# Four graph layers on one core: VectorE's additions taken in turns with its weighting and compares, the next chunk's scores last

### Which function is being tuned?

```python
# layer 0; scores of both ends, weight, sum at the target
s = leaky_relu(scores_src[src] + scores_trg[trg], negative_slope=0.2)
exp_s = jnp.exp(s - jnp.max(s))
denom = segment_sum(exp_s, trg)
out = segment_sum(proj[src] * (exp_s / (denom[trg] + 1e-16))[:, :, None], trg)
# layer 1, twice: unweighted
msg_sum = segment_sum(x[src], dst)
# layer 2, eight heads and then one: summed at src
e = jnp.exp(-leaky_relu(s_src[src] + s_dst[dst], 0.2))
h_prime = segment_sum(e[:, None] * h[dst], src)
# layer 3
alpha = leaky_relu(a_s[src] + a_d[dst], 0.2)
ex = jnp.exp(alpha - amax[dst])
agg = segment_sum((ex / denom[dst])[:, :, None] * h[src], dst)
```

### What does the change do?

In a weighted phase VectorE now starts a chunk with one addition and then takes a weighting and an addition in turns; after these come `turned`, the first step of the next chunk's scores, the one-hots, a piece of the node step and the rest of the scores. In an unweighted phase it is one addition, the one-hots, one addition, a piece of the node step, and then the compares of the slot build with the last two additions between them. Additions keep their order and their waits, and so does all that the other engines do.

```diff
@@ -251,11 +251,12 @@
         m.at["nodes"] += 1
         m.at["nodes_stored"] += 32
 
-    def make_columns(self, dve, q, u):
+    def make_columns(self, dve, q, u, between):
         m = self.m
 
         dve.wait_ge(m.cols_used, self.c0 + q - 1)
         for k in range(CG):
+            next(between, None)
             last = make_tiles(dve, m, m.edge[1], self.tiles[:, u % 2, k, :], self.at_tile, q * CG + k)
         last.then_inc(m.cols_built, 1)
 
@@ -1132,7 +1133,9 @@
                     return dve.tensor_tensor(r, r, wide(w.rearrange("p (h w) -> p h w", w=1), [P, heads, hw]), ALU.mult)
 
                 def add_sums(n, u, blocks):
+
                     for q in range(GC):
+                        yield
                         k = GC * n + q
                         dve.wait_ge(m.summed, g0 + k + 1)
                         wait(dve, m.added, g0 + k)
@@ -1164,38 +1167,42 @@
                             blocks = load_blocks(GC * n)
                         last_one = isinstance(n, int) and n + 1 >= CHUNKS
                         last_two = isinstance(n, int) and n + 2 >= CHUNKS
-                        if not below(n, 2):
-                            add_sums(n - 2, u + U - 2, blocks[GC * (u % LC):GC * (u % LC) + GC])
-                        next(node_steps, None)
-                        if not last_two:
-                            if weights:
-                                build_turned(n + 2, i, u + 2)
-                            build_onehot(n + 2, i, u + 2)
+                        adds = iter(()) if below(n, 2) else add_sums(n - 2, u + U - 2, blocks[GC * (u % LC):GC * (u % LC) + GC])
+                        next(adds, None)
                         if weights:
-
-                            scores = iter(()) if last_one else score_steps(n + 1, i, u + 1)
-                            done = next(scores, None)
+                            next(adds, None)
                             dve.wait_ge(m.exped, w0 + n + 1)
                             for j in range(C - act_tiles):
                                 last = weigh(u, j)
-                                if j == C - act_tiles - 1:
-                                    last.then_inc(m.weighted, 1)
-                                if done is not None:
-                                    dve.wait_ge(*done)
-                                    done = next(scores, None)
+                                next(adds, None)
+                            last.then_inc(m.weighted, 1)
+                            rest_of(adds)
+                            if not last_two:
+                                build_turned(n + 2, i, u + 2)
+                            scores = iter(()) if last_one else score_steps(n + 1, i, u + 1)
+                            done = next(scores, None)
+                        else:
+                            next(adds, None)
+                        if not last_two:
+                            build_onehot(n + 2, i, u + 2)
+                        if not weights:
+                            next(adds, None)
+                        next(node_steps, None)
+                        if weights:
                             while done is not None:
                                 dve.wait_ge(*done)
                                 done = next(scores, None)
                         if hooked(n):
-                            half.make_columns(dve, n, u)
+                            half.make_columns(dve, n, u, adds)
+                        rest_of(adds)
                         next(node_steps, None)
                     rest_of(node_steps)
 
                 loop(dve, body)
                 steps.settle()
                 blocks = load_blocks(GC * CHUNKS)
-                add_sums(CHUNKS - 2, W.LAST + U - 2, blocks[0:GC])
-                add_sums(CHUNKS - 1, W.LAST + U - 1, blocks[GC:2 * GC])
+                rest_of(add_sums(CHUNKS - 2, W.LAST + U - 2, blocks[0:GC]))
+                rest_of(add_sums(CHUNKS - 1, W.LAST + U - 1, blocks[GC:2 * GC]))
                 dve.wait_ge(m.added, g0 + W.GROUPS)
                 if build is not None:
                     half.decode(dve, step_of)
```

### What does the profiler show before the change?

How to read it: one execution, slowest core, us unless ns; L and a number is a source line. 1 busy time by engine, 2 the same in 40 slices (tenths; PEclk the granted TensorE clock), 3 DMA queues, 4 the chain that set the end, 5 groups by cost and what they waited for, 6 DMA issues and landing times. The chain is left out here.

```text
span 8836.3 us, 145087 instructions
## 1 busy us (share of the span) xinstructions
PE 6334.6 (72%) x30117; PEld 4108.4 (46%) x30118; DVE 6572.0 (74%) x17527; ACT 2800.8 (32%) x8101; POOL 5221.3 (59%) x5097
## 2 busy tenths in 40 slices
PE   2799677775687875787875777876566665777775
PEld 2344455554454543555552333433445553554554
DVE  9679878786677765777766878787577665888887
ACT  1789100002565643555532433333011011000000
POOL 0000677771677774766654666665577774766664
PEclk6899777777899997999988988888777776766665
DMA  2000455553344443433345767666455555544554
GB/s 71 0 0 0 110 131 131 131 131 72 103 116 115 111 111 88 129 113 112 114 111 156 197 180 192 187 190 146 104 144 142 145 144 92 132 118 120 125 125 96
DMA packets 709587, 1045.70 MB, mean 118 GB/s; under 512 B 293740, under 2 KB 509804, under 8 KB 708844
## 3 DMA queue, kind: packets, MB, share of 16 engines
q0 software_dynamic: 272384, 792.16, 35.2%
q1 hardware_dynamic: 436460, 245.33, 11.2%
HBM read 968.81 MB, written 68.16 MB: 117 GB/s over the span
## 5 line engine op out<-in xcount | busy, mean ns | idle before, releaser
L940 POOL DMA_INDIRECT rows<-table,slots x5088 | 5219.0, 1026 | 2532.6 <-issue 1459.0
L1029 PE MATMUL ps_sum<-rows,onehot 128*128 128x256 f32 (+3 forms) x10176 | 3781.3, 525 | 1342.2 <-DVE rows L1132 432.2
L1029 PEld LDWEIGHTS ps_sum<-rows,onehot 128*128 128x128 f32 x10176 | 2299.6, 238 | 2295.3 <-issue 1301.5
L1140 DVE TENSOR_TENSOR acc<-acc,ps_sum 128x256 f32 (+3 forms) x4208 | 1895.0, 450 | 1158.9 <-DVE acc L1140 465.9
L1084 DVE TENSOR_TENSOR onehot<-iota_row,slots 128x512 f32<-128x512 f32 x1272 | 870.0, 684 | 51.7 <-DMA slots<-slots_by_dst 29.6
L278 PE MATMUL ps_part_half<-tiles_half,lanes_half 128*128 128x440 f16 x3200 | 713.7, 369 | 99.6 <-DVE tiles_half L162 90.0
L966 ACT ACTIVATE raw<-score 128x32 f32<-128x32 f32 (+1 forms) x440 | 96.5, 219 | 1968.2 <-DVE score L1119 1956.5
L1010 PEld LDWEIGHTS ps_own<-sall,turned 128*128 128x128 bf16 x7776 | 422.1, 100 | 613.7 <-issue 527.1
L1010 PE MATMUL ps_own<-sall,turned 128*128 x7776 | 475.7, 170 | 277.6 <-DVE turned L1101 274.0
L174 ACT ACTIVATE lanes_half<-dist_half,code_by_src,neg_code_by_src 128x128 f32<-128x128 f32 x1600 | 659.0, 482 | 46.2 <-ACT dist_half L170 2.1
L1132 DVE TENSOR_TENSOR rows<-rows 128x256 f32<-128x256 f32 x1664 | 658.4, 417 | 0.2 <-issue 0.2
(11 more groups left out here) (332 smaller groups left out, 5738.1 us busy)
## 6 DMA issues: line engine op xcount, KB each, us to landing
rows<-table,slots POOLq DMA_INDIRECT x5088
near<-nodes_by_src SPq DMA_DIRECT2D x440, 128.0 KB
near<-nodes_by_dst SPq DMA_DIRECT2D x416, 128.0 KB
acc<-table SPq DMA_DIRECT2D x147, 128.0 KB
slots<-slots_by_dst SPq DMA_DIRECT2D x832, 4.0 KB
table<-rows_sage_out SPq DMA_DIRECT2D x49, 260.0 KB
x<-acc SPq DMA_DIRECT2D x98, 128.0 KB
acc<-x SPq DMA_DIRECT2D x98, 128.0 KB
```

The lines of the kernel that those rows point to most:

```text
L940: pool.indirect_dma_start(rows[:, u % R, j, :], None, T, bass.IndirectOffsetOnAxis(ap=slots[:, u % S, j, 0:1], axis=0)).then_inc(m.gathere ...
L1029: last = pe.matmul(ps_sum[(GC * u + q) % SUMS][:, 0:summed_cols], onehot[:, u % RO, G * q + j, :], rows[:, u % R, G * q + j, 0:summed_cols ...
L1140: dve.tensor_tensor(place, place, ps_sum[(GC * u + q) % SUMS][:, 0:summed_cols].rearrange("p (b w) -> p b w", b=1), ALU.add).then_inc(m.ad ...
```

### How long did it take before?

| | |
|---|---|
| median of 3 runs | 8847.88 us |
| the profiled execution, its own time | 8838.07 us |
| span of its profile | 8836.3 us |
| PE (matmul) busy | 6334.6 us, 72% |
| DVE busy | 6572.0 us, 74% |
| ACT busy | 2800.8 us, 32% |
| POOL busy | 5221.3 us, 59% |
| PE sums of a chunk into `ps_sum`, L1029 | 3781.3 us |
| DVE additions, L1140 | 1895.0 us, idle before them 1158.9 us |
| DVE one-hots, L1084 | 870.0 us |
| DVE weighting, L1132 | 1091.6 us (256 and 512 wide together) |

### What was predicted before the run?

Gathers were taken to bound three phases, VectorE's order to count in the others. Gaps of 245 us go, 42 + 30 return; 60% of the remaining 175, about 105, plus 10 gives 8848 - 115 = 8733 us, range 8640 to 8850.

### Did it help?

Change in run time: -2.4%.

The changed kernel takes 8632.95 us (median of 4 runs, 8628.1 to 8636.76) against 8848.82 us in the runs beside it: a ratio of 0.9758, 95% interval 0.9741 to 0.9775. It is 216 us faster; the forecast was 115 us, with a range that ended at 8640 us.

What follows compares the result with a forecast made beforehand.

Steps and rivals of the forecast that it cites:

- bare score steps: First and last attention: one step of the score chain now stands uncovered, about 0.2 us x 208 = 42 us added in each.
- the way over ScalarE: Last attention: VectorE waits for the exponential between scores and next weighting where a node step's function falls in between; 30 us added.
- the second sum phase and eight heads together: The two other phases where VectorE's order counts; 137 us of the additions' idle gaps were given to them.
- the three phases that gathers pace: First attention, first sum phase, one head: gathers set the time, so a shorter VectorE turn buys almost nothing; 10 us gained.
- the gaps between additions: Edge phases: VectorE idles 465.9 us between successive additions, 108.5 in the last attention; 245 us of this was to go.
- 60% of the time taken from VectorE: Three phases where VectorE's order counts: of 175 us left, about 105 shorten the kernel, as TensorE and gathers take over.
- the slower way that was named: Strongest opposite case: ScalarE round trip bare in most of 856 weighted chunks, some 0.3 us each; 8900 us; slower by over 0.2%: 0.19.
- late additions that hold TensorE's banks: Part of the same opposite case, beside the bare ScalarE round trip: late additions keep TensorE's banks occupied; together 8900 us.

### Why was the prediction right in direction and too small?

**The main cause, shown.** Additions into `acc` that directly follow one another start 0.64 us apart; with a weighting, a compare or a one-hot between them the next instruction of the row starts 0.34 us behind an addition of 256 columns. With the whole change in place but the four additions of a chunk put back one after another, the kernel took 8923.98 us (1.0083 of before) against 8632.95 us (0.9758): the alternation is worth 288 us. The new places of weighting and scores, which that kernel keeps, cost 73 us of the kernel (0.0083 of 8849), and the two make up the measured 216 us. With additions in pairs in the first and last attention, which leaves two of three such links, 100 us came back. With the old order kept and only the additions moved in between, the commonest turn of the last attention fell from 4.71 to 3.79 us.

**By phases.** By the forecast's own terms 22 us of its 115 were the last attention's (108 of gaps, less 42 for bare score steps and 30 for the way over ScalarE, of which 60%), 82 us those of the second sum phase and eight heads together, and 10 us those of the other three. They gained 92, 62 and 50 us. So the last attention was 70 us short and the three phases that gathers pace 40 us, and the two in the middle were 20 us too much.

**That the gaps between additions are the gain: right, and mis-sized.** This is the main step that failed. The forecast took the idle time that the page names, 108.5 us for the last attention. The chain costs more than its idle time: 0.30 us a link by the starts, 0.90 us a turn, 187 us in 208 turns of that phase. In the Trainium skill, "VectorE: DVE Perf Modes", section "Rules for kernel authors", the advice for chained operations is to minimize their count and not the semaphores between them. Taken alone it would give nothing for this change, and the measurement decides otherwise: with the count unchanged at 4208 additions and the same waits on them, the order moved the start of the next instruction from 0.64 to 0.34 us behind an addition's. The same skill's "Vector Engine (DVE) Microarchitecture Reference", section "Measured stream behaviour on trn2", gives 1.0417 ns a column and about 75 ns an instruction after overlap, by which an operation of 256 columns would take an estimated 0.342 us. The 0.34 us between starts agree, and the 0.42 us of length are not the price of an instruction in a full row.

**That gathers pace three phases, which give 10 us: half right, the second step that failed.** These are the first attention, the first sum phase and the one-head phase, where the page before has GpSimd's digit at 7 (70 to 80% busy). They gained 11.6, 11.7 and 27.0 us, less than the 38.3, 23.8 and 92.3 us of the others, and still 50 and not 10. Digit 7 was read as a floor that had been reached. At 1.25 us a gather the floors would be 1040, 1040 and 1100 us; from the first gather of each phase to the end of its last one the trace before shows 1092.7, 1077.6 and 1166.7 us, and the trace after 1083.1, 1067.3 and 1149.9. So before the change 38 to 67 us lay between the gathers and their floor, and 37 of the 50 us came off there; 76 to 88% of the gathers started within 1.35 us of the one before, and not all.

**That 60% of the time taken from VectorE reaches the end: too low for the last attention.** The turn without a node step fell by 0.51 us there (by the median, 4.71 to 4.20), 106 us in 208 turns, and the phase by 92.3 us, 87%. Little of it shows in such turns: their mean fell by 0.23 us only, to 5.01 us, which is what four gathers take, and that of the turns with a node step by 0.87 us.

**That the score chain would stand bare, 42 us in each of two phases: about right for the phases, partly by luck.** The forecast saw one bare step of 0.2 us. In the last attention the row shows two: the third step starts 0.20 to 0.23 us behind the second, and the first addition 0.31 us (median) behind the third, where each had taken 0.08 to 0.09 us. With all additions first the turn without a node step is 0.35 us longer than before (median), 73 us in 208 turns, of which the phase shows 47 us. The first attention, with one more step in its chain, took 57 us more. No idle line shows this price: before the last score step of the last attention the page's group has 7.1 us in all. It is the lost overlap of short instructions, again to be read from starts.

**That the way over ScalarE would cost 30 us: wrong, it costs nearly nothing.** Before all 3204 weightings VectorE waited 5.0 us for exponentials (0.7, 4.0 and 0.3 us by shape). One addition and the step to it cover the 0.22 to 0.32 us function, and the slower way that was named, 0.3 us bare in most of 856 chunks, did not come.

**What the forecast did not see: why the scores had to move.** It counted their new place as a cost only. With additions in turns and the scores kept among the weightings the kernel took 8779.79 us in the old order (0.9918), and 8845.12 us (1.0004) with the builds behind; with the scores last, 8673.84 us (0.9812) and 8632.95 us (0.9758). The first score step waits for the next chunk's rows: 580.8 us in all with later additions and weightings behind it, against 207.6 us in the same kernel with the scores last. So the last place leaves the score chain bare and still saves, over all, 94 us in one pair of runs and 218 us in the other, where early scores wait for TensorE's lookup as well (342.5 us against 58.8 with the scores last). What such a wait holds up differs by phase. The forecast had named late additions that hold TensorE's banks as a way to be slower, and in the first and last attention of the first of these kernels TensorE did wait for additions, 265.4 and 279.7 us against 22.0 and 49.7 before. In eight heads, where both kernels lost most, it waited 3.1 and 1.7 us. There VectorE itself stood before the first score step, for rows 149.0 and 175.7 us, against 46.8 and 78.1 us with the scores last. That its idle time, and the weightings behind it, are what the phase lost is read from these waits; no run took one wait away and left the others.

### What carries over to other kernels?

Where an in-order engine has a chain of dependent instructions and independent ones beside it, alternate them, and price a link by the distance of two starts against that of two independent instructions (0.64 against 0.34 us here), not by the idle time of the page. A turn without extra work may already be shorter than its transfers; then the gain shows in the long turns, and the mean over all turns has to be compared. Before something is moved in between, look for what waits ahead of it: an instruction that waits for a transfer did better behind the work that was ready, even with its own chain then bare (ratio 0.9812 against 0.9918, and 0.9758 against 1.0004). An engine whose digit says that it runs at its floor may still be some per cent above it; compare the time from its first to its last instruction in the phase with the floor itself.

### What did the runs show of the hardware?

In full rows of the last attention, independent two-input VectorE instructions of 256 or 260 fp32 columns start 0.34 us apart though each is 0.42 us long in the trace. An addition that waits for the one before starts 0.21 us after that one's end, 0.64 us after its start; at 512 columns the two distances are 0.60 and 0.90 us (medians). Behind a score step of 16 columns an independent weighting starts after 0.08 us, and the next score step, which waits for it, after 0.20 to 0.23 us. In the three phases that gathers pace one gather followed another every 1.25 us.

Over the last attention the granted clock of TensorE was 0.65 before and 0.68 after, between its two levels of 1.2 and 2.4 GHz, while the matmul's busy share went from 938 of 1330 us to 925 of 1238 us. The clock is not what made the phase shorter: with the old order and the additions in turns the phase took 1249.2 us at 0.66, so 81 of the 92 us came with 0.01 of clock, and with the scores back among the weightings it took 1262.5 us at 0.70, more time at a higher clock. What part the clock had in the last 11 us was not tested.
